# Moving the preparation pieces of a pipelined attention kernel to earlier units

**Profiler page.** How to read it: one execution, slowest core, us unless ns; L and a number is a source line. 1 busy time by engine, 2 the same in 40 slices (tenths; PEclk the granted TensorE clock), 3 DMA queues, 4 the chain that set the end, 5 groups by cost and what they waited for, 6 DMA issues and landing times.

```text
span 4172.1 us, 79316 instructions
## 1 busy us (share of the span) xinstructions
PE 3737.8 (90%) x24532; PEld 1929.6 (46%) x24532; DVE 2663.0 (64%) x4612; ACT 1888.4 (45%) x3423; POOL 832.0 (20%) x396
## 2 busy tenths in 40 slices
PE   3899999989989998999989999899999989899898
PEld 2444445445444444445445444444444444444444
DVE  4666666666666666666666656666666666666565
ACT  0244444444444444444444444445444444444443
POOL 3221121212211221122112211221121112211121
PEclk7799999999999999999999999999999999999999
DMA  5344443455344444543444344445534444355343
GB/s 136 86 110 124 131 119 102 120 135 126 92 133 127 109 111 122 140 108 106 127 125 122 98 132 126 110 106 133 139 102 113 129 124 116 104 137 124 97 116 103
DMA packets 201852, 492.31 MB, mean 118 GB/s; under 512 B 61028, under 2 KB 102020, under 8 KB 191588
## 3 DMA queue, kind: packets, MB, share of 16 engines
q10 hardware_dynamic: 116012, 329.75, 31.0%
q1 hardware_dynamic: 85376, 156.84, 14.0%
HBM read 202.86 MB, written 193.97 MB: 95 GB/s over the span
## 4 chain that ended last, share of the span: by engine, by line
PE 60%; DVE 8%; DMA 8%; issue 6%; ACT 5%; POOL 4%; ACTq 4%; SPq 3%; POOLq 0%; DVEq 0%
PE ps_u L1023 14%; PE ps_m L987 14%; PE ps_s L1013 11%; PE ps_m L978 9%; DVE mx L758 6%; PE ps_m L941 4%; DMA qs<-d_h 4%; ACT probs L653 3%; PE ps_m L1042 2%; DMA qm<-rel_a 2%; PE ps_m L950 2%; POOL qx L472 2%; POOL rel_b L470 2%; ACTq L553 2%; DMA rsum<-rec_b 1%
## 5 line engine op out<-in xcount | busy, mean ns | idle before, releaser
L758 DVE TENSOR_REDUCE mx<-ps_m 128x1 f32<-128x512 f32 x3136 | 2005.8, 684 | 1192.7 <-PE ps_m L987 1183.9
L653 ACT ACTIVATE probs<-ps_s 128x512 f32<-128x512 f32 x3072 | 1684.4, 599 | 1423.9 <-PE ps_s L1013 1010.0
L1013 PE MATMUL ps_s<-qs,ks 128*128 128x512 f32 x3072 | 1296.5, 457 | 175.1 <-ACT probs L653 92.3
L987 PE MATMUL ps_m<-km,qm 80*128 80x512 f32 x3136 | 1235.1, 447 | 102.6 <-ACT rel_b L535 31.7
L1013 PEld LDWEIGHTS ps_s<-qs,ks 128*128 128x128 f32 x3072 | 572.3, 193 | 815.8 <-ACT probs L653 440.7
L1023 PE MATMUL ps_u<-probs,vv 128*32 128x512 f32 x6176 | 855.9, 628 | 27.1 <-DVE att L855 26.2
L987 PEld LDWEIGHTS ps_m<-km,qm 80*128 80x128 f32 x3136 | 588.2, 196 | 623.8 <-DVE mx L758 229.5
L978 PE MATMUL ps_m<-qx,tab 128*128 128x32 bf16 x9600 | 458.5, 206 | 39.2 <-POOL qx L472 34.3
L978 PEld LDWEIGHTS ps_m<-qx,tab 128*128 128x128 bf16 x9600 | 407.3, 105 | 153.6 <-issue 92.6
L470 POOL TENSOR_TENSOR rel_b<-qk,qx 64x1024 f32<-64x1024 f32 x50 | 121.4, 2428 | 1675.8 <-DVE qx L741 1675.8
L483 POOL TENSOR_TENSOR rel_a<-rel_b,zero 128x1024 fp32r<-128x1024 f32 x100 | 189.3, 1893 | 988.8 <-ACT rel_b L535 988.8
(11 more groups left out here) (86 smaller groups left out, 1259.4 us busy)
## 6 DMA issues: line engine op xcount, KB each, us to landing
qm<-rel_a SPq DMA_DIRECT2D x398, 128.0 KB, 3.4
qs<-d_w ACTq DMA_DIRECT2D x196, 256.0 KB
qs<-d_h SPq DMA_DIRECT2D x1344, 32.0 KB
ks<-d_k ACTq DMA_DIRECT2D x98, 384.0 KB
qs<-d_q ACTq DMA_DIRECT2D x98, 384.0 KB
d_q<-qk_a ACTq DMA_DIRECT2D x98, 256.0 KB, 3.4
d_k<-qk_a ACTq DMA_DIRECT2D x98, 256.0 KB, 4.3
d_w<-rel_a ACTq DMA_DIRECT2D x49, 512.0 KB, 3.1
```

Source lines behind the costliest of these rows:

```text
L653: nc.scalar.activation(probs[:, unit % RING, HALF * step:HALF * step + HALF], ps_s[n % BANKS][:], ACT.Exp).then_inc(exp_done, 1)
L758: nc.vector.tensor_reduce(mx[:, j, n // 2, n % 2:n % 2 + 1], bank[no % BANKS][:], AX.X, ALU.max).then_inc(free[no % BANKS], 1)
L987: nc.tensor.matmul(dst[:], qm[0:M_ROWS, j, P * (n // 2):P * (n // 2) + P], km[0:M_ROWS, j, HALF * (n % 2):HALF * (n % 2) + HALF], start=Tr ...
L1013: nc.tensor.matmul(ps_s[n % BANKS][:], ks[p][:, j, P * c:P * c + P], qs[p][:, j, cols], start=True, stop=True).then_inc(scores_ready, 1)
```

**Old kernel.**

| what | value |
|---|---|
| time, median of 3 runs | 4171.06 us (4166.14 to 4177.03) |
| the profiled execution's own time | 4173.79 us |
| span of its trace | 4172.1 us |
| TensorE matmul busy | 3737.8 us, 90% |
| VectorE busy | 2663.0 us, 64% |
| ScalarE busy | 1888.4 us, 45% |
| GpSimd busy | 832.0 us, 20% |
| mean granted TensorE clock | 0.957 |

**Task.**

```python
def _L0_conv_ref(x, qkv_w, qkv_b, proj_w, proj_b, rel_pos_h, rel_pos_w):
    ...
    qkv = x @ qkv_w.T + qkv_b
    ...
    attn = jnp.einsum('bqc,bkc->bqk', q * scale, k)
    ...
    rel_h = jnp.einsum('bhwc,hkc->bhwk', r_q, Rh)
    rel_w = jnp.einsum('bhwc,wkc->bhwk', r_q, Rw)
    attn = (attn.reshape(b * NH, h, w, h, w) + rel_h[:, :, :, :, None] + rel_w[:, :, :, None, :]).reshape(b * NH, h * w, h * w)
    attn = jax.nn.softmax(attn, axis=-1)
    out = attn @ v
    ...
    return out @ proj_w.T + proj_b
...
x = x + _L0_conv_ref(_gn(x), ...)
x = x + _L1_conv_ref(_gn(x), ..., 12)
```

**Modification.** It alters only places and assumed costs. The four pairs of table products move from units 20, 22, 24, 26 to 17, 18, 21, 22; the q and k projections from 14, 15 to 12, 13, with their splitting from 16 to 14; the spreading of reciprocals from (11, 2) and (13, 2) to (10, 2) and (12, 2); the output projection from 16, 17, 18 to 14, 15, 16. In the groups that prepare an image, the last transpositions and both steps of group norm come one or two units sooner. The operands of the maxima for three heads are filled at 25, 26, 29 instead of 28, 29, 30. The planner counts 1.75 us for a half projection of q and k and 1.9 us for that of v, instead of 0.95 us.

```diff
-    places = {**V_AT, **QK_AT, **{(11 + 2 * n, 2): ("norm", n) for n in range(2)}}
+    places = {**V_AT, **QK_AT, **{(10 + 2 * n, 2): ("norm", n) for n in range(2)}}
     if s % GPI == 0:
-        places.update({(16 + n, 1): ("proj", n) for n in range(3)})
+        places.update({(14 + n, 1): ("proj", n) for n in range(3)})
     if s % GPI == 1:
-        places.update({(2, 0): ("xt", 0), (3, 2): ("xt", 1), (5, 0): ("xt", 2), (6, 2): ("xt", 3)})
-        places.update({(9, 1): ("gn", 0), (11, 1): ("gn", 1)})
+        places.update({(2, 0): ("xt", 0), (3, 2): ("xt", 1), (4, 2): ("xt", 2), (5, 2): ("xt", 3)})
+        places.update({(7, 2): ("gn", 0), (9, 1): ("gn", 1)})
...
-M_AT = (28, 29, 30)
+M_AT = (25, 26, 29)
...
-PE_TIME = {..., "qk": 0.95, "q2": 0, "v": 0.95, ...}
+PE_TIME = {..., "qk": 1.75, "q2": 0, "v": 1.9, ...}
...
-REL_AT = (20, 22, 24, 26)
-QK_AT = {(14, 0): ("qk", 0), (15, 0): ("qk", 1), (16, 2): ("q2", 0)}
+REL_AT = (17, 18, 21, 22)
+QK_AT = {(12, 0): ("qk", 0), (13, 0): ("qk", 1), (14, 2): ("q2", 0)}
```

More of the change, by code:

```diff
@@ L142 @@
 PE_STEP, PE_VALUES = 0.24, 1.25
-PE_TIME = {"max": 0.24, "turn": 0.12, "rel": 1.0, "relq": 1.0, "qk": 0.95, "q2": 0, "v": 0.95, "vt": 0.8, "norm": 0.25, "proj": 1.9, "xt": 0.6, "gn": 0.4}
+PE_TIME = {"max": 0.24, "turn": 0.12, "rel": 1.0, "relq": 1.0, "qk": 1.75, "q2": 0, "v": 1.9, "vt": 0.8, "norm": 0.25, "proj": 1.9, "xt": 0.6, "gn": 0.4}
 DVE_TIME = {"max": 0.7, "turn": 0.28, ("qk", 1): 1.4, "q2": 1.9, "vt": 0.85, "norm": 0.7, "proj": 0.7, "xt": 1.4, ("gn", 0): 0.8, ("gn", 1): 1.2}
```

**Effect.** The edit cost 3.6% of the run time.

The changed kernel takes 4324.51 us (median of 4 runs, 4319.91 to 4330.93), against 4174.05 us for the kernel before on the same chip: a ratio of 1.0356, with a 95% interval of 1.032 to 1.0392. It is slower by about 150 us, not by the 20 us that were forecast, and outside the range.

The account below looks back on a forecast made before the run. The prediction took TensorE to bound the kernel, with only its waits able to move; added waits of +67 us and savings of -47 us summed to +20 us, a little slower at 4190 us, range 4130 to 4235 us.

Parts of the forecast that it names:

- only TensorE's waits can move: Premise for the whole kernel: TensorE bounds it and gets no less work, so the change alters only its waits.
- the unit that was lost between the second projection and the first table products: Five units become four before the first table products: 0.9 us longer wait for q in 32 groups, +29 us.
- the first kind would not wait: Ahead of the table products, added waits were counted only in the 32 groups without the output projection.
- The reciprocals: Gathered at unit 9 but spread in unit 10: wait 1.4 instead of 0.53 us, counted 0.8 us in 48 groups, +38 us.
- The gains: Waits removed at maxima operands, stack rows and banks, -47 us in the sum.
- operands of the maxima that come sooner: First product for a maximum in a third of the groups: operands filled three units sooner, about -27 us of 29.0 us.
- the stack rows of the scores: SyncE's issues no longer crowd at a group's end: -10 us of 46.0 us of waits.
- small waits for banks: Truer costs in the planner may save -10 us of these TensorE waits.
- The way to the other side: Lengthened waits absorbed by later ScalarE and stack-row waits, all named operand and stack waits vanish: about 4130 us.

**Why the prediction was wrong.**

**The main cause.** TensorE's products with the position tables were put one unit (two scores of 128 x 512 and what is placed beside them) too close behind the projections of q and k, whose result reaches them through ScalarE, VectorE and GpSimd. With the table products alone moved one unit later, the changed kernel took 4172.8 us instead of 4324.5 us, the time of the kernel before (ratio 0.9985, 0.9969 to 1.0002). The reverse holds as well: moving the projections one unit closer to the table products in the kernel before, with no other edit, cost 106 us (4284.2 us). Of the 147 us between the spans of the changed kernel and that with the tables one unit later (4322.3 and 4175.3 us), 74.5 us are waits for GpSimd's last part of q (84.2 and 9.7 us), and 64 us are longer matmul busy time (3891.1 and 3826.9 us) at a lower granted clock (0.921 and 0.946). This is the account of the profile; no run changed the clock alone, and busy time is not all time lost, as with the tables one unit later it is 89 us above that of the kernel before at the same time.

**The step that failed** was that only TensorE's waits can move: the sum put the time of the matmuls themselves at nothing. All idle time, forecast to change by +20 us, changed by -3 us (434.3 to 431.2 us), while matmul busy time grew by 153 us at a lower granted clock. The miss is largest in the price of the unit that was lost between the second projection and the first table products. The forecast counted it as a wait alone, 0.9 us in 32 groups, 29 us; the runs put it at 106 us in the old arrangement and at 147 us in the new one. Two things were wrong there.

- The wait itself was too small. Without the start (9.7 us before, 10.3 us after), 24.6 us in 32 waits became 73.9 us: from 0.77 to 2.3 us each, so +49 us. The forecast took the unit off and gave back a maximum for it; the planner left 2 maxima where 4 had been in the group looked at (6, when it counted no VectorE time for the splitting of q). About half of the growth only took the place of other waits: the 9.97 us from the second projection to the tables stayed, and TensorE's whole idle time in them grew from 1.61 to 2.37 us on average, 24 us in 32 groups. So the 29 us were near the idle time that was added there.
- The clock, the larger miss, was not in the sum at all. "TensorE bounds the kernel ... only its waits can move" held for the work, not for its speed. A wait of 2.2 to 2.4 us, in a stream that is otherwise 90% busy, was followed by the clock's lower level in 32 of 32 groups, where 11 of 32 had shown it before, and the same 24532 matmuls took 153 us more than before. The Trainium skill (TensorE: Matmul & The Clock Gate, What's actually happening) says that the array's clock is gated low by default and that activity releases it; the rows agree: 0.89 us of work in 3 us, then 0.73 and 0.70.

Where TensorE had work ahead of the same new places, it did not wait, and the groups took no longer than before. This is seen in the trace itself, by the time from a group's first score to the next group's (of the last group, to the end), averaged over the 16 groups of each kind:

| kind of group | before | after | after, tables one unit later |
|---|---|---|---|
| with output projection ahead of the tables | 84.0 us | 84.0 us | 82.2 us |
| preparing the next image | 86.8 us | 87.9 us | 85.2 us |
| neither | 79.9 us | 88.0 us | 83.3 us |

The forecast had said that the first kind would not wait, and that held. Yet these groups too took 1.8 us more than with the tables one unit later, 29 of the 147 us, though in neither kernel they wait ahead of the tables. So the wait ahead of the tables in the same group is not the whole loss.

**The reciprocals.** They normalise the group before; a DMA gathers them, and TensorE then spreads them, after the change one unit sooner. The forecast was 0.8 us in 48 groups, +38 us, with some taken back by later waits. Alone, this part cost 52 us (4229.8 us against 4178.1 us): the wait grew by 48 us, from 21.5 to 69.2 us, but all idle time only by 23 us (434.3 to 457.7 us), as other waits took back the rest. Matmul busy time grew by 33 us, and the clock fell from 0.957 to 0.944. So the wait and its partial absorption came as forecast; what the sum missed, 14 us, is again the time of the matmuls.

**The gains.** The forecast was -27 us for operands of the maxima that come sooner, -10 us for the stack rows of the scores and -10 us for small waits for banks. Measured as waits, the operands of the maxima went from 29.0 us to none listed, the stack rows from 46.0 to 11.4 us, and the waits for ScalarE's exponentials, which the forecast had not named as a gain, from 92.3 to 58.3 us. All waits but the two that grew (49.9 and 53.1 us) fell by 106 us together, over twice the forecast. As a remainder in time (150 us in all, less 147 for the tables and 52 for the reciprocals) the rest of the change is worth about -50 us. That this lies near the forecast of -47 us is luck more than a confirmation: the remainder takes the parts to add up, holds the clock as well, and was not run by itself.

**The way to the other side** that the forecast named was that longer waits are absorbed by other ones, at about 4130 us. In total the longer waits were made up for, as idle time is 434.3 us before and 431.2 us after, and it still did not help, because matmul busy time grew. The figure itself does not come out of its words: with all of the 29.0 and 46.0 us gone and nothing added, 4171 us would have become 4096 us; 4130 us fits the gains of 37 us that were counted for these two.

**What stays open.** In the group looked at, the clock falls a second time, some 14 us after the first fall. Filling about half of the gap with extra products left the fall at the first table products in 5 of 32 groups instead of 32, but a fall 10 to 20 us behind the first table products in 44 of 48 groups (37 without the extra products), and won only 17 us (4307.1 us), with overlapping intervals. The later falls come in groups without a gap too, and with the tables one unit later they are fewer (17 of 48). So the arrangement has a part in them; which part of it is not shown. Since the first gap was never fully closed with the table products at these places, the runs do not tell how much of the 64 us hangs on the gap and how much on the places.

**What to carry to other kernels.**

When a piece moves closer to its producer, count the latency of the whole chain to it (here projection, ScalarE, VectorE, GpSimd, VectorE, GpSimd: 9.97 us before and after) against the work that the new schedule really leaves in between, not against the old wait plus one unit. Where the granted clock falls behind a gap, as here, price the gap twice: the wait, and the slower work behind it. Compare busy time and granted clock at equal instruction counts, since equal idle time can hide the loss, and do so over all groups, since one group can show a clock that the next does not. Filling a gap with work that needs a link of the same chain only moves the wait.

**Unexpected in the hardware.**

- Waits of 2.2 to 2.4 us ahead of the table products were followed by the clock's lower level (0.50) in 32 of 32 groups, in a stream that is otherwise 90% busy. The length of this one wait does not decide it: with waits of 0.7 to 0.9 us the kernel before showed the fall in 11 of 32 groups, and with waits cut to 1.0 to 1.3 us by five extra products ahead of the tables 5 of 32 did.
- These five extra products of 128 x 512, in a row on the same operands, took 1.33 us, 0.27 us each; the five scores of the same width just ahead of them took 2.27 us, 0.45 us each.
